# A pipeline of five stages over 16 batches: the loop over batches 3 to 13 written out on every engine

## The edit

The loop is replaced by a Python loop, so that each of passes 3 to 13 is emitted as instructions of its own. Batch numbers, and with them all wait values and addresses, are constants in them. Order and kind of the arithmetic on each engine stay.

```diff
-        def run(engine, iteration, qkv_weights, first_weights, last_weights):
+        def run(iteration, qkv_weights, first_weights, last_weights):
             ...
             last_weights()
-            iteration(1)
-            iteration(2)
-            with engine.Fori(3, B - 2) as i:
+            for i in range(1, B + 2):
                 iteration(i)
-            iteration(B - 2)
-            iteration(B - 1)
-            iteration(B)
-            iteration(B + 1)
...
             iteration(-1)
-            iteration(0)
-            iteration(1)
-            iteration(2)
-            with sp.Fori(3, B - 2) as i:
-                iteration(i)
-            for i in range(B - 2, B + 2):
+            for i in range(B + 2):
                 iteration(i)
```

More of the change, by code:

```diff
@@ L621, in iteration @@
                         pool.tensor_tensor(rs2[:, :], var2[:, :], half[:, 0:TT], ALU.pow).then_inc(rs2_r, 1)
-            run(pool, iteration, nothing, first_weights, nothing)
+            run(iteration, nothing, first_weights, nothing)
         @block.tensor
@@ L913, in iteration @@
                     heads_turn(GROUPS - 1)
-            run(pe, iteration, nothing, nothing, nothing)
+            run(iteration, nothing, nothing, nothing)
         @block.scalar
@@ L1068, in _ @@
             act.wait_ge(s_gk, 1)
-            run(act, iteration, lambda: qkv_weights((0, 1)), nothing, lambda: act.wait_ge(s_gam, 7))
+            run(iteration, lambda: qkv_weights((0, 1)), nothing, lambda: act.wait_ge(s_gam, 7))
         @block.vector
@@ L1399, in iteration @@
                     value_lo(qkv, 1)
-            run(dve, iteration, nothing, nothing, last_weights)
+            run(iteration, nothing, nothing, last_weights)
 def kernel(x, cond_2048, L0_cond_W_emb, L0_cond_b_emb, L0_cond_g_norm, L0_cond_W_qkv, L0_cond_g_q, L0_cond_g_k,
```

## The computation

```python
# x: (16, 256, 512), cond: (16, 512); one row of cond per batch
scale, shift = split(cond @ W_emb + b_emb)
xn  = rms_norm(x, g_norm) * (1 + scale) + shift
q, k, v = heads(xn @ W_qkv)                      # 16 heads of 32
q, k = rms_norm(q, g_q), rms_norm(k, g_k)
o = softmax(q @ k.T * 32 ** -0.5) @ v            # 256 x 256 per head
y = o + o @ W_out
h = gelu(bitlinear(y, w_fc))                     # layer norm, weights rounded to -1, 0, 1
return x + bitlinear(h, w_proj)                  # inner width 2048
```

## The kernel as it stood

| what the page says | value |
|---|---|
| time of the profiled execution | 1118.45 us |
| its span | 1116.7 us |
| instructions executed | 26222 |
| TensorE (PE) busy | 1057.9 us, 95% |
| VectorE (DVE) busy | 864.6 us, 77% |
| ScalarE (ACT) busy | 809.1 us, 72% |
| GpSimd (POOL) busy | 542.3 us, 49% |
| PE's part of the chain that ended last | 90% |
| instruction queues q8 and q14 | 29 packets, 0.48 MB, and 16 packets, 0.13 MB |
| all DMA | 79549 packets, 76.05 MB |

### Its profile

How to read it: one execution, slowest core, us unless ns; L and a number is a source line. 1 busy time by engine, 2 the same in 40 slices (tenths; PEclk the granted TensorE clock), 3 DMA queues, 4 the chain that set the end, 5 groups by cost and what they waited for, 6 DMA issues and landing times.

```text
span 1116.7 us, 26222 instructions
## 1 busy us (share of the span) xinstructions
PE 1057.9 (95%) x9428; PEld 668.6 (60%) x9428; DVE 864.6 (77%) x1623; ACT 809.1 (72%) x1372; POOL 542.3 (49%) x358
## 2 busy tenths in 40 slices
PE   4767899999999999999999999999999999999898
PEld 1334555656666565766666576666656566666555
DVE  4689758788787878788787878878787887878646
ACT  4786675868768586877868686786858687684944
POOL 1622271745629083653809274471917456290703
PEclk8869899999999999999999999999999999999989
DMA  9811203131131323112131312113131311212100
GB/s 343 313 42 34 80 12 77 58 69 52 36 83 42 75 61 75 57 35 64 42 94 43 75 57 49 57 35 94 43 75 57 62 56 35 46 39 58 58 20 20
DMA packets 79549, 76.05 MB, mean 68 GB/s; under 512 B 8848, under 2 KB 60048, under 8 KB 78992
## 3 DMA queue, kind: packets, MB, share of 16 engines
q1 hardware_dynamic: 79504, 75.45, 24.0%
HBM read 41.72 MB, written 8.40 MB: 45 GB/s over the span
## 4 chain that ended last, share of the span: by engine, by line
PE 90%; DVE 5%; ACT 3%; issue 1%; DMA 0%; SPq 0%; ACTq 0%; POOL 0%; DVEq 0%
PE F L849 10%; PE F L850 10%; PE F L690 9%; PE F L692 9%; PE QA L658 4%; PE QA L659 4%; PE QA L660 4%; PE QB L658 3%; PE QB L659 3%; PE QB L660 3%; PE T L887 3%; PE SB L747 2%; PE SA L747 2%; PE PV L764 2%; PE PV L763 2%; PE PV L762 2%
## 5 line engine op out<-in xcount | busy, mean ns | idle before, releaser
L849 PE MATMUL F<-yT_hi,fc_t 128*128 128x256 f16 x1024 | 228.0, 274 | 0.0
L850 PE MATMUL F<-yT_lo,fc_t 128*128 128x256 f16 x1024 | 227.6, 274 | 0.0
L617 POOL TENSOR_TENSOR rqk<-ssq,half 128x16 f32<-128x16 f32 x64 | 192.2, 3009 | 62.0 <-DVE ssq L1328 62.0
L690 PE MATMUL F<-proj_t,hs 128*128 128x512 f16 x512 | 194.1, 379 | 0.0
L692 PE MATMUL F<-proj_t,hs 128*128 128x512 f16 x512 | 193.8, 378 | 0.0
L586 POOL TENSOR_TENSOR acc<-acc,hg 128x512 f32<-128x512 f32 x96 | 152.0, 1583 | 11.5 <-ACT hg L991 2.8
L1294 DVE SCALAR_TENSOR_TENSOR hs<-hg,g_inv,hs 128x512 f16<-128x512 f32 x128 | 111.3, 869 | 57.1 <-ACT hs L996 56.9
L991 ACT ACTIVATE hg<-F,g_fc 128x512 f32<-128x512 f32 x128 | 87.3, 682 | 51.0 <-PE F L850 49.5
L586 POOL TENSOR_TENSOR acc<-hg 128x512 f32<-128x512 f32 x16 | 20.2, 1266 | 212.7 <-DVE hs L1294 162.2
L580 POOL TENSOR_TENSOR rs<-var,half 128x1 f32<-128x1 f32 x32 | 17.6, 550 | 213.3 <-DVE var L1174 213.3
L593 POOL TENSOR_TENSOR acc<-acc,hq 128x512 f32<-128x512 f32 x90 | 114.1, 1268 | 13.0 <-ACT hq L1053 4.7
(11 more groups left out here) (206 smaller groups left out, 2724.6 us busy)
## 6 DMA issues: line engine op xcount, KB each, us to landing
stk<-qkT SPq DMA_DIRECT2D x128, 128.0 KB, 2.5
xtok<-in_x SPq DMA_DIRECT2D x17, 512.0 KB, 3.7
xT_sb<-in_xT SPq DMA_DIRECT2D x16, 512.0 KB, 3.2
stk<-qkT SPq DMA_DIRECT2D x128, 64.0 KB, 2.1
xres<-in_x SPq DMA_DIRECT2D x15, 512.0 KB, 3.3
out<-xres SPq DMA_DIRECT2D x15, 512.0 KB, 2.8
stk<-in_w_emb SPq DMA_DIRECT2D x4, 512.0 KB, 5.1
fc_t<-in_w_qkv SPq DMA_DIRECT2D x2, 1024.0 KB, 11.7
```

The source lines that it names most:

```text
L617: pool.tensor_tensor(rqk[:, n % 2, :], ssq[:, n % 2, :], half[:, :], ALU.pow).then_inc(rqk_r, 1)
L690: pe.matmul(FB[t][:, :], hs[:, 0, k // 2, col:col + P], proj_t[:, k, :], start=(k == 0), stop=False)
L849: pe.matmul(dst, w, yT_hi[:, k, :], start=(k == 0), stop=False)
L850: mm = pe.matmul(dst, w, yT_lo[:, k, :], start=False, stop=(k == KT - 1))
```

## Forecast, written ahead of the run

The prediction took TensorE to bound the changed stretch. Ten back branches at 0.31 us (3.1 us) and 0.07 us for leaving the loop, together 3.2 us off 1118.8, gave 1115.6 us, range 1114.7 to 1117.2.

## Measured

New time over old: 0.9975, so close to no change.

The written-out kernel took a median of 1116.95 us in 12 runs against 1118.31 us in 12 runs of the kernel before. The ratio is 0.9975, with a 95% interval of 0.9964 to 0.9986, so it is faster by about a quarter of a per cent. That ratio is the one of the means, 1115.56 against 1118.38 us, 2.8 us apart; the medians lie only 1.36 us apart, because the times of after fall into two groups and their median lies in the upper one. The runs of before stay within 1117.69 and 1119.58 us. The groups of after are seven runs from 1116.83 to 1117.71 us and five from 1112.78 to 1113.84 us. The profiled execution is one of the upper group (1117.71 us, span 1115.6 us).

What follows compares the result with a forecast made beforehand.

Steps and rivals of the forecast that it cites:

- TensorE bounds the loop: From pass 2 to 3 TensorE is busy for 63.89 of 63.96 us; the other engines have slack.
- Pass 2 shows what straight code costs, and ten more bodies stream in without a stall: Straight pass 2 takes 63.96 us, looped 64.28; ten more bodies fetched without stall, else 6 us lost (slower: chance 0.05).
- The whole difference is TensorE's branch, and registers on the other engines cost nothing: At each looped pass's end the back branch costs TensorE about 0.31 us; register waits in the body cost nothing.
- Passes before and after the loop stay as they are: Outside the former loop no work is removed or moved, so these passes add nothing to the 3.2 us gain.
- the sum of 3.2 us: Over the former loop: ten back branches at 0.31 us give 3.1 us, leaving the loop 0.07 us more.

## Review

### Why the prediction was right, and which step of it was not

The kernel got faster because a steady pass, one turn of the former loop, became shorter: 63.95 us in place of 64.27, 3.24 us from pass 2 to pass 13 of a kernel of 1118 us. Two things made it longer in the loop: the back branch on TensorE, which opened its start-to-start gap at the end of each pass from 0.22 to 0.53 us, and VectorE's waits on register values, for whose result TensorE waits late in the pass. With TensorE and VectorE alone written out the stretch shrank by 3.29 us, all of it. The shares depend on the order, as the two overlap: writing out TensorE took 2.49 us off when the other engines still looped, and 1.55 us when they were written out already. The measured ratio of 0.9975 (0.9964 to 0.9986) stands for about 2.8 us in the mean of the runs; it holds the shorter passes together with differences at the kernel's start and end that come and go from run to run.

**TensorE bounds the loop: right.** Passes of straight code, written out without a loop, keep it busy for 63.87 of 63.94 us.

**Pass 2 shows what straight code costs, and ten more bodies stream in without a stall: right for TensorE, and nearly so for the others.** The prediction read 63.96 us from pass 2, which was straight code already. In the first profile all written-out passes but two took it, within 0.02 us, while the fetched code rose from 0.61 to 1.55 MB. The Trainium skill says in "Runtime: NRT & Kernel Launch", section "Instruction fetch mechanics", that the sequencer streams a long kernel's code by itself, and that a taken branch whose target is out of the stretch held ready must wait for a fetch by DMA. The trace agrees on the first, with the number above. The second is not what the gap of 0.31 us was: in the kernel before no instruction packet moved from 305 to 962 us, while ten branches were taken, and each stood in TensorE's queue for 0.21 to 0.24 us with two register instructions behind it. The exceptions are pass 6, at 64.00 us, and pass 13, at 64.23 us: in pass 13 ScalarE stood idle for 0.37 us behind its own operation, and TensorE waited 0.35 us later in that pass. The long pass 13 came in all four profiles of the written-out kernel. ScalarE's 0.37 us stood in pass 13 also where TensorE alone looped, and not in the two kernels in which ScalarE kept its loop. GpSimd and the sync engine were written out and looped together with ScalarE, so whose code it was is not separated, and that it was a late fetch is a guess that was not tried.

**The whole difference is TensorE's branch, and registers on the other engines cost nothing: wrong, with the right sum.** The gap at the branch (0.31 us) and the difference of the passes (0.32) agreed, and from this the prediction concluded that the waits in the body were free. That they agreed was luck: the pass holds three parts, of which two cancel. Against straight code TensorE lost 0.33 us at the branch, made up 0.12 us in small waits that a late TensorE finds shorter, and lost 0.12 us again where it waited for VectorE. With TensorE alone written out a pass took 64.03 us, still 0.08 over straight code; with VectorE written out too it was 63.95, so those 0.08 us were VectorE's loop. They are put down to its register waits by the timelines: three in a row made one operation start 0.28 us after the one ahead in place of 0.11, the only matmul that came late is one that waits for what follows it, and both were gone with VectorE written out. No kernel kept VectorE's branch and dropped only the waits. With TensorE alone in the loop a pass took 64.10 us although the branch's gap was there in full: about 0.15 us were made up in two small waits later in the pass. So a branch that opens the gap by 0.31 us is worth 0.15 us of a pass here when the other engines are on time, and 0.25 us (2.49 us over ten branches) when they carry registers too. Had only TensorE been written out, the prediction's reasoning would have said 3.2 us, and 2.5 were found.

**Passes before and after the loop stay as they are: wrong for single executions.** The prediction took 1115.6 us from the sum of 3.2 us. No run lies within 1.2 us of it, and that the mean of the twelve runs is 1115.56 us is luck: the times are 1112.8 to 1113.8 us in one group and 1116.8 to 1117.7 us in the other, and the range of 1114.7 to 1117.2 us held the median of 1116.95 us but only three of the twelve runs. In both groups the middle of the kernel takes the same time (831.63 and 831.64 us from pass 2 to pass 15). Two profiled executions lie 4.7 us apart. 2.5 of these are at the change from pass 15 to 16, where TensorE ran at a granted clock of 0.50 (1.2 GHz) for 6.8 us in the one of 1115.6 us and at 1.00 (2.4 GHz) in the one of 1110.9 us. Another 2.0 us are ahead of pass 2, and 1.4 of them in TensorE's first sixteen matmuls, whose spacing halved from 0.85 to 0.43 us at the eighth in the slower execution and at the fifth in the faster.

The late fall of the clock came after 4 us in which TensorE was busy for 2.43 us; in the shorter execution TensorE was busy for 2.41 us at that place and the clock stayed. There the clock fell 21 us earlier, for 3.4 us and at a cost of about 0.28 us, after 4 us with 1.66 us of work, a stretch that the longer execution had too, without a fall. So the same work does and does not bring the fall. The Trainium skill says in "TensorE: Matmul & The Clock Gate", section "Part 1: The HAM clock gate (the "warmup" mystery)", that what the clock gate goes by runs free and is not reset when a kernel starts, so that the point of the clock's transition varies by about half a microsecond from run to run. That the fall moves from run to run agrees with this; its two places lie 21 us apart, which is far more.

The kernel before has its fall in the costly place in the one execution that was profiled (57.59 us for that stretch, against 57.61 in the longer of the two and 55.11 in the shorter), and its runs show no second group. The kernels with TensorE alone written out and with TensorE alone looping had in their profiles both a short early fall and a short late one, and 57.2 us for the stretch, so the early fall does not need the whole change. What decides the place for a given run, and why it was not met without the change, stayed open.

### What to carry to other kernels

Where a loop has a peeled copy of its body, the trace already holds the price of the loop: compare the lengths of passes. It is a price for all engines together, and does not divide by reading one gap; to learn whose it is, write out one engine at a time and also all but that one, since the parts need not add up (here 2.49 us for TensorE alone and 1.69 us for all the others, against 3.24 for all). TensorE and VectorE alone gave the whole gain of the passes, with 1.44 MB of code fetched in place of 1.55. An interval of times that is wider than the kernel's own spread before the change asks for profiles of both groups, before the difference is explained.

### What the runs showed that was not expected

- A back branch cost TensorE 0.31 us between two starts even though its work and its code were at hand. A taken branch stood in its queue for 0.21 to 0.24 us, in those of the other engines for 0.05 to 0.07. VectorE paid 0.17 us for three waits on register values in place of constants.
- In TensorE-bound passes that look full (63.87 of 63.94 us busy) there were still waits that took back 0.15 us of a delay of 0.30.
- The same 55 us of work took 2.50 us more where the granted clock fell to half for 6.8 us late in it than where it fell for 3.4 us some 20 us earlier.
- The first sixteen matmuls took from 8.54 to 9.96 us in executions of one and the same kernel.
- With TensorE in the loop and the others written out the instruction queue q8 moved 28 packets, with TensorE written out 75: that queue's extra packets are TensorE's code. All 47 of them came without a stall of TensorE that the trace shows.
